# Gated delta sublayer of a decoder: output mix taken transposed, the loop over groups unrolled, projections of the last quad spread through the next

## Time and profile before

| | |
|---|---|
| time, median of 3 (lowest to highest) | 4608.13 us (4607.64 to 4612.19) |
| the profiled execution: its time, its span | 4600.1 us, 4598.3 us |
| busy over the span: TensorE, VectorE, ScalarE, GpSimd | 80%, 57%, 39%, 17% |
| gated delta, first part outside the loop | 2120 to 2164 us |
| gated delta, the loop, four turns of four quads | 2164 to 3551 us, so 347 us a turn |
| one turn (2510 to 2857 us): TensorE, VectorE, ScalarE, GpSimd busy | 291.3, 207.8, 134.1, 70.6 us |
| granted TensorE clock in that turn | 0.90 of full speed |

### The profile page before, as it was taken

One profiled execution on the slowest core, in us unless ns is written; L12 is line 12 of the kernel. 1 busy time (PEld: TensorE's weight loads), 2 busy tenths in 40 slices (PEclk: granted clock), 3 DMA queues, 4 the chain that ended last, 5 costly groups with the idle time before them and its releaser, 6 DMA issues. The chain is left out here.

```text
span 4598.3 us, 89191 instructions
## 1 busy us (share of the span) xinstructions
PE 3674.8 (80%) x37028; PEld 2368.7 (52%) x37028; DVE 2627.4 (57%) x5346; ACT 1774.5 (39%) x3300; POOL 803.8 (17%) x727
## 2 busy tenths in 40 slices
PE   7867877877888777598888888888887587888887
PEld 4533444453455444355565566565565354545555
DVE  5766755463355455523665665565665476766754
ACT  5733333552233333123343343343343244444432
POOL 0000000000144433000212122121221032323310
PEclk9967888898988877798988988988998699999988
DMA  1000000100100000101000000000001100000000
GB/s 58 10 22 12 0 12 0 38 32 11 55 0 0 14 14 0 65 0 42 3 2 3 3 2 3 3 2 3 3 2 43 63 1 0 0 0 0 0 0 18
DMA packets 15578, 61.97 MB, mean 13 GB/s; under 512 B 544, under 2 KB 11296, under 8 KB 13600
## 3 DMA queue, kind: packets, MB, share of 16 engines
q1 hardware_dynamic: 15264, 57.40, 3.3%
HBM read 55.30 MB, written 2.10 MB: 12 GB/s over the span
## 5 line engine op out<-in xcount | busy, mean ns | idle before, releaser
L2904 PE MATMUL bank<-l_xnT,weights_odd 128*128 128x512 f32 x512 | 248.1, 633 | 15.7 <-ACT l_qk_heads L3028 8.4
L2989 POOL TENSOR_TENSOR l_halves_swapped<-l_halves_swapped,constants 128x512 f32<-128x512 f32 x128 | 147.5, 1152 | 390.0 <-ACT l_halves_swapped L3021 390.0
L2676 ACT COPY l_off_diag_y_then_z<-bank 128x512 f32<-128x512 f32 x80 | 46.9, 586 | 373.6 <-PE bank L2409 307.8
L2904 PEld LDWEIGHTS bank<-l_xnT,weights_odd 128*128 128x128 f32 x512 | 100.2, 203 | 137.6 <-issue 105.4
L2281 DVE SCALAR_TENSOR_TENSOR l_q_heads<-l_conv_in,weights_odd,l_q_heads 128x512 f32<-128x512 f32 x204 | 164.2, 805 | 7.2
L2577 DVE TENSOR_TENSOR l_invT_blocks<-l_invT_blocks,bank 128x512 f32<-128x512 f32 x64 | 44.0, 688 | 217.3 <-PE bank L2420 217.3
L2507 PE MATMUL bank<-weights_odd,weights_even 128*128 128x256 f32 x512 | 147.3, 444 | 8.2 <-ACT weights_even L2722 6.9
L2201 PE MATMUL bank<-l_xnT,weights_odd 128*128 128x512 f32 x288 | 153.8, 644 | 0.0
L2420 PE MATMUL bank<-l_invT_blocks,l_off_diag_y_then_z 32*32 32x32 f32 x8192 | 95.8, 196 | 65.8 <-issue 65.6
L2420 PEld LDWEIGHTS bank<-l_invT_blocks,l_off_diag_y_then_z 32*32 32x32 f32 x8192 | 82.4, 107 | 126.0 <-issue 84.4
L623 POOL MEMSET l_v_padded<- 128x4096 f32 x2 | 7.0, 3513 | 801.5 <-POOLq L148 785.5
(11 more groups left out here) (490 smaller groups left out, 9406.8 us busy)
## 6 DMA issues: line engine op xcount, KB each, us to landing
weights_odd<-in_weights_dram SPq DMA_DIRECT2D x1, 7314.0 KB, 20.5
weights_odd<-in_weights_dram SPq DMA_DIRECT2D x1, 7248.5 KB, 20.6
weights_even<-in_weights_dram SPq DMA_DIRECT2D x1, 4618.0 KB, 14.4
weights_even<-in_weights_dram SPq DMA_DIRECT2D x1, 4608.0 KB, 13.8
weights_odd<-in_ctx_dram SPq DMA_DIRECT2D x2, 2048.0 KB, 12.1
weights_even<-in_weights_dram SPq DMA_DIRECT2D x1, 3468.0 KB, 11.5
weights_even<-in_weights_dram SPq DMA_DIRECT2D x1, 3072.0 KB, 9.9
weights_odd<-in_weights_dram SPq DMA_DIRECT2D x1, 2132.0 KB, 7.9
```

The costliest lines, as they stand in the source:

```text
L2904: last = pe.matmul(out, a, b, start=(k == 0), stop=(k == KC - 1))
L2989: pool.tensor_tensor(by_seq(sw[:, n % 2, :]), by_seq(sw[:, n % 2, :]), table("rope128_sin"), ALU.mult).then_inc(s.rot_sin, 1)
```

```diff
+                def sums(Q):
+                    pe.wait_ge(s.o_squared, GB * (Q + 1))
+                    pe.wait_ge(s.ss_sd, Q + 2 if Q + 1 < QUADS else Q + 1)
+                    for j in range(GB):
+                        last = pe.matmul(bank[2][BLOCKS[j], :], C["ones"][:, 0:S], Z[:, j, :], start=True, stop=True,
+                                         tile_position=(0, S * j))
+                    last.then_inc(s.sums_ready, 1)
+
+                def turn_sums(Q):
+                    pe.wait_ge(s.sums_copied, Q + 1)
+                    for h in range(H):
+                        last = pe.matmul(bank[2][:, h * GB:(h + 1) * GB], osq[:, h * P:(h + 1) * P],
+                                         ident.rearrange("p (j i) -> p j i", j=GB)[:, :, 0], start=True, stop=True)
+                    last.then_inc(s.sums_turned, 1)
+
+                def project(Q, m):
+                    h = m // 2
+                    if m == 0:
+                        pe.wait_ge(s.o_gated, GB * (Q + 1))
+                        pe.wait_ge(s.o_var, Q + 1)
+                    else:
+                        pe.wait_ge(s.x_done, SYS * Q + 2 * m)
+                    if Q % 4 == 2 and m in (0, 2):
+                        group = Q // 4 + 1
+                        if group < GROUPS:
+                            pe.wait_ge(s.cumT_ready if m else s.bg_taken, group + 1)
+                    for i in range(2):
+                        j = 2 * (m % 2) + i
+                        last = pe.matmul(bank[2][:, i * D:(i + 1) * D], og[:, h, j * P:(j + 1) * P],
+                                         wo[:, 4 * (Q % 4) + h, :], start=True, stop=True)
+                    last.then_inc(s.out_ready, 1)
+
+                for Q in range(QUADS):
+                    quad, gi, ahead = Q % 4, Q // 4, Q + 1 < QUADS
+                    turns = quad == 3 and ahead
+
...
                     def decays():
-                        if quad:
-                            pe.wait_ge(s.oT_ready, n4)
-                            pe.wait_ge(s.o_taken, n4)
+                        if Q:
+                            pe.wait_ge(s.o_gated, GB * Q)
...
-                    def x(l):
-                        pe.wait_ge(s.y_copied, quad * (LM + 1) + l)
+                    def x(l, amid=None):
+                        pe.wait_ge(s.y_copied, Q * (LM + 1) + l)
                         if l == 1:
-                            pe.wait_ge(s.m_ready, n4 + 1)
+                            pe.wait_ge(s.m_ready, GB * Q + 1)
                         for n in range(SYS):
+                            if amid and n == SYS // 2:
+                                amid()
                             o = slice(S * n, S * n + S)
                             for r in BLOCKS:
                                 last = pe.matmul(bank[4][r, o], Yc[r, o], Wc[r, o], start=True, stop=True,
@@ -2422,7 +2430,7 @@
                         last.then_inc(s.x_ready, 1)
...
                     def mix(j):
-                        pe.wait_ge(s.z_copied, n4 + j + 1)
-                        if j == 3:
-                            pe.wait_ge(s.o_taken, n4 + 2)
+                        pe.wait_ge(s.z_copied, GB * Q + j + 1)
                         for h in range(H):
                             o = slice(h * P, (h + 1) * P)
-                            last = pe.matmul(bank[O_BANK[j]][:, o], M[:, j, o], Z[:, j, o], start=True, stop=True)
+                            last = pe.matmul(bank[O_BANK[j]][:, o], Z[:, j, o], M[:, j, o], start=True, stop=True)
                         last.then_inc(s.o_ready, 1)
...
-                    if last_quad:
-                        pe.wait_ge(s.x_done, n4)
-                        pe_turn(pe, True)
-                    key_query(0), key_query(1), key_query(2), key_query(3)
-                    if last_quad:
-                        pe.wait_ge(s.ss_sd, quad)
-                        pe_bg(pe)
-                    tile(0, 0), tile(0, 1), tile(1, 0), tile(1, 1)
-                    y(1), tile(2, 0), x(1), tile(2, 1), gate(0, 0)
-                    if last_quad:
-                        pe_cum(pe)
-                    y(2), gate(0, 1), x(2), gate(1, 0), gate(1, 1), turn_v()
-                    y(3), tile(3, 0), x(3), tile(3, 1), gate(2, 0)
-                    y(4), gate(2, 1), x(4), gate(3, 0), gate(3, 1)
-                    y_pairs(), tile(4, 0), x_pairs(), tile(4, 1), tile(5, 0)
-                    y_halves(), tile(5, 1), pe_squares(pe, quad, 0), x_halves(), pe_squares(pe, quad, 1)
-                    z(0), z(1), z(2), pe_squares(pe, quad, 2), z(3)
-                    mix(0), mix(1), pe_squares(pe, quad, 3), mix(2), mix(3), pe_squares(pe, quad, 4)
-                    turn_out(0), turn_out(1), project(0), turn_out(2), project(1), turn_out(3), project(2), project(3)
+                    decays(), key_key(), pe_squares(pe, Q, 4)
+                    if turns:
+                        pe_turn(pe, gi + 1)
+                    key_query(0), key_query(1)
+                    if Q:
+                        sums(Q - 1)
+                    key_query(2), key_query(3), tile(0, 0), tile(0, 1)
+                    if Q:
+                        turn_sums(Q - 1)
+                    tile(1, 0), tile(1, 1)
+                    if turns:
+                        pe_bg(pe, gi + 1)
+                    y(1), out(0), x(1), out(1), gate(0, 0)
+                    if turns:
+                        pe_cum(pe, gi + 1)
+                    y(2), out(2), x(2, lambda: gate(0, 1)), tile(2, 0), tile(2, 1), turn_v()
+                    y(3), out(3), x(3, lambda: gate(1, 0)), out(4), gate(1, 1)
+                    y(4), out(5), x(4, lambda: tile(3, 0)), tile(3, 1), out(6)
+                    y_pairs(), gate(2, 0), x_pairs(), gate(2, 1), out(7), gate(3, 0), gate(3, 1)
+                    y_halves(), tile(4, 0), squares(0), x_halves(), tile(4, 1), tile(5, 0), tile(5, 1)
+                    z(0), z(1), squares(1), z(2), z(3)
+                    squares(2), mix(0), mix(1), squares(3), mix(2), mix(3)
+                last = QUADS - 1
...
+                def add(Q, m):
+                    g = Q // 4 * GB
+                    dve.wait_ge(s.o_rsd, Q + 1)
+                    dve.wait_ge(s.out_ready, 8 * Q + m + 1)
+                    for i in range(2):
+                        j, n = 2 * (m % 2) + i, SYS * Q + 2 * m + i
+                        if m >= 2:
+                            dve.wait_ge(s.x_done, n - 3)
+                        elif Q % 4:
+                            dve.wait_ge(s.x_done, SYS * Q)
+                        dve.scalar_tensor_tensor(core.x[:, g + j, :], bank[2][:, i * D:(i + 1) * D],
+                                                 orsd[:, j, m // 2:m // 2 + 1], core.x[:, g + j, :], ALU.mult,
+                                                 ALU.add).then_inc(s.x_done, 1)
+
+                for Q in range(QUADS):
+                    quad, gi, e, ahead = Q % 4, Q // 4, Q % 2, Q + 1 < QUADS
+                    turns = quad == 3 and ahead
 
...
+                    def gated(j):
+                        dve.wait_ge(s.o_squared, GB * Q + j + 1)
+                        if Q:
+                            dve.wait_ge(s.out_ready, 8 * Q)
+                        dve.scalar_tensor_tensor(by_head(og, j), heads(bank[O_BANK[j]][:, :]), W["norm_w"], by_head(sg, j), ALU.mult,
+                                                 ALU.mult).then_inc(s.o_gated, 1)
+
...
+                    dve.wait_ge(s.factors_ready, 2 * (Q + 1))
+                    dve.wait_ge(s.kk_ready, Q + 1)
+                    key_weights(0), key_weights(1), key_weights(2), key_weights(3)
+                    if Q:
+                        variance(Q - 1)
...
+                        inverse_root(Q - 1)
+                    weights(0), weights(1), adds(0)
                     update(1), invert(1), weights(2), weights(3)
-                    if last_quad:
-                        dve_cum(dve)
+                    if turns:
+                        dve_logs(dve, gi + 1)
+                    adds(1)
+                    if turns:
+                        dve_cum(dve, gi + 1)
+                    adds(2)
                     update(2), invert(2), conv(0)
-                    dve.wait_ge(s.v_turned, quad + 1)
+                    dve.wait_ge(s.v_turned, Q + 1)
                     for j in range(GB):
                         dve.tensor_scalar(vz[:, j, :], bank[7][:, j * P:(j + 1) * P], sd[:, e, j, H:H + 1], None,
                                           ALU.mult).then_inc(s.v_ready, 1)
-                    update(3), invert(3), conv(1)
-                    update(4), invert(4), conv(2)
-                    cross(1), cross(0), conv(3)
-                    whole(0), whole(1), conv(4)
-                    take(0), conv(5), take(1), reduce(0), take(2), scale(0), reduce(1), take(3)
-                    scale(1), reduce(2), scale(2), reduce(3), scale(3)
-                    if quad == 0:
```

(130 more changed lines are left out.)

403 lines of the change are left out of this document (170 added, 233 removed).

## The result

| | before | changed |
|---|---|---|
| time, median (lowest to highest) | 4608.19 us (4607.64 to 4612.19) | 4494.33 us (4488.45 to 4501.03) |
| span of the profiled execution | 4598.3 us | 4488.9 us |
| ratio, 95% interval | | 0.9744 (0.9728 to 0.9760) |

The changed kernel is 113.9 us faster. The two traces divide the difference of the spans, 109.4 us, as follows. A quad is counted from its first decay matmul on TensorE to that of the next.

A forecast was written before the change was run, and what follows sets the result against it. TensorE was taken to bound the stage, busy 72.8 of 86.7 us a quad. Terms of -14.8 and +8.7 gave -6.1 a quad, about -98 for sixteen; +14 in the next layer gave 4524, likeliest 4515 us, range 4450 to 4575.

The forecast's parts named there:

- transposes of 3.55 us a quad: End of a quad on TensorE: transposes of the output are removed, saving 3.55 us busy per quad.
- 4.95 us of waits at the end of a quad: TensorE idle time removed per quad: 2.5 us before the output transposes, 2.45 where the last mix waits for VectorE.
- the clock at 3 us a quad: TensorE, each quad: less idle time before restarts leaves less work at the low clock, estimated to save 3 us.
- The case for slower: Levels' serial chain: eight one-bank addition pairs add 7.7 us a quad, no clock gain 3 more; 4696 us; slower, chance 0.04.
- the last quad come out even: Last quad: needless work for a next group goes, but its projections come at the end alone; no net change.
- The sums of squares: Added per quad on TensorE: four matmuls over 512 columns, costing 4.3 us.
- The matmul pair in the middle of a level's product: Second product of each level: a pair set amid it takes about half of 3.85 us idle, saving 1.9 a quad.
- The turn of the loop: Loop's turn, once in four quads: 5.45 us of idle time goes, saving 1.4 us per quad.
- The head wait of the decays: Ahead of the next decays: an added wait for the last gated tile, about 3.5 us per quad.
- The wait in sublayer 10 behind the second load of weights: Next layer: another 4618 KB load, 14.4 us, stands ahead of the context data TensorE waits for; +14 us.

## Why the prediction was right in direction and range, and where its steps missed

The forecast was 4515 us (4450 to 4575), faster; the measured time is 4494.33 us, from 4608.19. The main cause is not the one that the sum was built on: the projections of a quad now run in gaps of the next quad's inversion, and with them put back at the end of their own quad 84.5 of the 113.9 us gained were lost.

**What pays is where the projections stand.** The prediction booked the gain to work and waits that the new layout removes: transposes of 3.55 us a quad and 4.95 us of waits at the end of a quad. Both did go. But with the new layout kept, and sums, projections and additions put back at the end of their own quad, the kernel took 4578.8 us. A quad (the second to the fifteenth) took 85.8 us so, against 86.6 before the change and 78.1 with it. The step that failed was to put no term on the move of the projections: it had them between the products of the next quad's inversion only as the way to end slower, and there they saved 7.7 us a quad. The 0.8 us a quad that was left without the move is not the worth of the layout in general. In that variant nothing stood between the two products of a level, where the kernel before had tiles and gate products, and TensorE waited 53.8 us there in fifteen quads for ScalarE's copy, which it did not before. The new layout with those fillers put back and the projections at the end was not tried.

**Why the move pays: the levels had room, and the clock goes with it.** Where a level's second product waits for ScalarE's copy, the projections now run; TensorE waited 53.8 us there in fifteen quads with the projections at the end, and 17.8 with them in the levels. Over the second to the fifteenth quad idle time fell by 47.2 us in all. The other 60.4 us are busy time of as many TensorE instructions (20991 records in both), at a mean granted clock of 0.89 and 0.96. The clock has two levels here: two key-query matmuls took 3.42 us just behind an idle stretch, at a mean granted clock of 0.56, and 1.98 us a little later, at 1.00; the projections at the sublayer's end ran at 0.50. The page "TensorE: Matmul & The Clock Gate" of the Trainium skill, Part 1, says that the clock runs at 1.2 GHz unless activity of the engine releases it to 2.4. The trace agrees with it: the shares 0.50 and 1.00 are these two levels. The prediction put the clock at 3 us a quad. Between the kernel with the projections at the end and the changed one it is 4.3. Between the kernel before and the changed one it is about 2, an estimate: busy time fell by 3.5 us a quad, 3.55 of transposes went and 2.0 of sums and their turning came.

**The case for slower was wrong.** It held that eight pairs of additions in one bank would stretch the serial chain of the levels by 7.7 us a quad. With projections and additions left out of the levels altogether, the second to the fifteenth quad took 1078.1 us against 1093.7: their full price is 1.1 us a quad. The chain waits for copies, updates and transposes of other engines, so a pair of 256-column matmuls and its additions fit between. Only at the sublayer's end, with nothing else to run, do pair and additions alternate as feared: 3.1 us a pair, eight times. The prediction had the last quad come out even, its projections at the end alone against the work for a next group that goes. It took 96.5 us, against 89.9 before the change: it holds two quads' projections, those of the quad ahead of it in its levels and its own at the low clock.

**Sizes that were off.** The sums of squares were priced at 4.3 us a quad by four full-width matmuls of 512 columns; they take 1.07 together. The matmul pair in the middle of a level's product was priced at 1.9 us a quad, 30 us in all; with the pairs put behind the products the kernel took 4497.9 us, which is not told from 4494.3. The turn of the loop was priced at 5.45 us each; a quad that ended with it took 6.4 us more than the others before the change, and one at the same place 3.3 more after it, so about 3 us went. A barrier alone is not seen to cost them: with one put back between the groups the kernel took 4493.8 us, no difference. The head wait of the decays was put at 3.5 us and is 2.63.

**What gives back.** The wait in sublayer 10 behind the second load of weights was put at +14 us. It came to +10.5, and with that load moved one sublayer later the first group took 37.4 us, but TensorE then waited 15.56 us in sublayer 11 where it had waited 5.49, and the whole gained nothing. A further 10.4 us, which the prediction did not have, come in unchanged sublayers (below), and the start of the sublayer gained 7.5 us that it did not have either. Errors of both signs met: the quads gained 122.7 us in all sixteen where 98 were forecast, and 20.9 us came back behind them where 14 were. That the total fell 21 us from the forecast is in part luck.

**What stays open.** How the 7.7 us a quad divide between clock and idle time as causes is not separate: the clock fell in both variants whose idle time rose, and no run held one fixed.

## What to carry to other kernels

When a serial inversion alternates between engines, a stage with a long chain of its own is best cut into short pieces and laid between the steps of the next tile's inversion: 7.7 us of projections cost 1.1 there, and as a block at the end of the quad, with their places left empty, they cost 84.5 of the 113.9 us gained. Price a removed wait by the chain that will end last in its place, and price idle time of TensorE twice, once as itself and once for the clock of the work beside it. Look also at the tile that has no successor: what fills gaps elsewhere stands alone there.

## What the runs showed of the hardware that was not expected

**Four narrow matmuls at the price of one.** Four float32 matmuls with 128 rows, 32 columns of the array each and 512 moving columns took 1.06 us together (L2316 of the changed kernel at 2626.30 us, eight records); with all 128 columns, sixteen of 512 moving columns took 17.2 us, so 1.08 us each. The page "TensorEngine Tiling (Array Packing)" of the Trainium skill, Performance Considerations, calls this 4x column tiling for 32 columns of the stationary side; the trace agrees with it.

**VectorE starts late behind a loop's turn in a sublayer that was not changed.** Of the 10.4 us that the part after sublayer 10's first group lost, 8.0 are waits of TensorE in sublayer 11, where VectorE begins the second, third and fourth turn late, and TensorE waits for it. Groups of waits at VectorE's first instruction, first in the kernel before, then in the changed one:

```profile
  PEq L148: 5.5, 4
```
```profile
  issue: 12.3, 3
  PEq L148: 1.3, 1
```

and TensorE's first transpose of such a turn, before and changed:

```profile
3846.58 1.66 PE L2883 MATMUL bank<-constants,l_xn 128*128 128x128 f32 x5 [5.49 <-DVE l_xn L2942]
```
```profile
3730.03 1.87 PE L2923 MATMUL bank<-constants,l_xn 128*128 128x128 f32 x6 [8.33 <-DVE l_xn L2982]
```

The instructions are the same and wait for nothing that the profile names. With the projections at the end, no pair in the middle, a barrier between groups or the later load, the waits put down to "issue" are 12.6, 12.3, 11.9 and 12.0 us. With the projections and additions left out of the levels, they are gone: 5.5 us in four, as in the kernel before, and everything behind sublayer 10's first group took 1004.9 us. So the late start comes and goes with the program ahead of sublayer 11. That it is how that program is laid out is only argued; no run isolates it.
